# Repeated maxima matmuls sized per half step, and gate and up of the experts as three float32r products of split weights

### What is the reference?

```python
# attention, nh = 16, hd = 16
attn = einsum('bhqd,bhkd->bhqk', q, k) / sqrt(hd) + bias        # bias = slope * (key - 511)
probs = softmax(where(causal, attn, finfo.min), axis=-1)
x = x + layernorm(einsum('bhqk,bhkd->bhqd', probs, v) @ Wo)
# experts, E = 8, TOP_K = 2, H = 256, I = 512
routing_weights, expert_indices = top_k(x @ Wr + br, 2)
c = softmax(routing_weights) spread over the 8 experts
gate = einsum('bsh,ehi->besi', x, W1)
up = einsum('bsh,ehi->besi', x, W3)
y = einsum('besi,eih->besh', silu(gate) * up, W2)
x = x + layernorm(einsum('bse,besh->bsh', c, y))
```

### Which lines change?

Maxima: the constant count of repeats is gone. For each half step of attention, for the whole stage, the program estimates TensorE's own time (`half_time`), takes it from 1160 ns for each maxima unit plus 50 ns, and issues each unit as many times as the rest holds at 215 ns a repeat, at least once.

Experts: every weight of gate and up is split into a high part rounded to float32r and the rest, also float32r, and so are the turned rows. A product of 256 channels is now six float32r matmuls (high·high, high·low, low·high, two each) where it was two float32 matmuls. The split of W1 is done by VectorE during the last attention chunk, that of W3 by ScalarE (high) and VectorE (low) in the last three steps of combine. VectorE makes both parts of each tile's rows. The silu writes into the buffer of the hidden layer and so waits for its transposes.

Space: the second copies of W1 and W3 take memory, so W2 is loaded later: half of it (for the last expert a quarter) during combine, the rest after the last scatter, since the scattered rows lie in its place in a ring of four chunks. The buffers of combine and mix lie in the places of weights that aren't in use then.

```diff
-WARMING = 4
...
+            def half_time(n, b, half, before):
+
+
+                def first(m, j):
+                    return max(0, j - TPC * (m % NCH)) * P
+
+                time = 110 + (CH - first(n, b)) * 5 // 12 + (110 if b >= TPC * (n % NCH) else 0)
+                q0, q1 = max(first(*before), half * CH // 2), (half + 1) * CH // 2
+                return time + (250 + (q1 - q0) * 16 // 9 if q0 < q1 else 0)
...
                         for h in (2 * half, 2 * half + 1):
                             scores(n, b, h)
-                        for _ in PLAN.get(2 * (step0(n) + b) + half, ()):
-                            max_unit(n_max, i_max, 2 if n < WARMING else 1)
+                        units = PLAN.get(2 * (step0(n) + b) + half, ())
+                        spare = len(units) * 1160 + 50 - half_time(n, b, half, before or (n, b))
+                        for _ in units:
+                            max_unit(n_max, i_max, max(1, spare // (len(units) * 215)))
...
+            dve.wait_ge(weights_in, 16 * len(weight_loads))
+            split_weights(nc.vector, splits, high_ready, low_ready, 0)
+
+
+def split_weights(eng, splits, high_ready, low_ready, base):
+
+
+    for i, (whole, high) in enumerate(splits):
+        eng.tensor_copy(high.bitcast(F32R), whole).then_inc(high_ready, 1)
+        eng.wait_ge(high_ready, base + i + 1)
+        eng.tensor_tensor(whole.bitcast(F32R), whole, high, ALU.subtract).then_inc(low_ready, 1)
...
+        xn2 = flat_w2[:, FF // P * E * C - RING * TPC * ROW:].rearrange("p (t c) -> p t c", c=ROW)
+        tokens = kit.sb("c_tokens", [P, NT])
...
+                for dst, src in w2_loads[0][(n - 4) * 2:(n - 3) * 2] if n >= 4 else ():
+                    sp.dma_start(dst, src).then_inc(weights_in_w2, 16)
+            for s in range(RING):
+                sp.wait_ge(scattered[s], TOPK * TPC * 16 * (NCH // RING))
+            for dst, src in w2_loads[1]:
+                sp.dma_start(dst, src).then_inc(weights_in_w2, 16)
...
+                            ap=x_place[:, k, t:t + 1], axis=0), in_=xn2[:, t % (RING * TPC), :],
+                            in_offset=None).then_inc(scattered[n % RING], 16)
+            for s in range(RING):
+                pool.wait_ge(scattered[s], TOPK * TPC * 16 * (NCH // RING))
...
+            def take_highs(first, end):
+                for whole, high in splits[first:end]:
+                    nc.scalar.activation(high.bitcast(F32R), whole, ACT.Copy).then_inc(high_ready, 1)
...
+                    if n - 1 >= RING:
+                        act.wait_ge(scattered[(n - 1) % RING], TOPK * TPC * 16 * ((n - 1) // RING))
+                    norm(1, n - 1, xn2[:, ring, 0:C], x1[:, here, :], x2_ready)
...
+                if n >= NCH:
+                    take_highs(3 * (n - NCH), 3 * (n - NCH + 1))
...
+            def take_lows(first, end):
+                for i in range(first, end):
+                    whole, high = splits[i]
+                    dve.wait_ge(high_ready, split_base + i + 1)
+                    nc.vector.tensor_tensor(whole.bitcast(F32R), whole, high, ALU.subtract).then_inc(low_ready, 1)
...
+                if n > NCH:
+                    take_lows(2 * (n - NCH - 1), 2 * (n - NCH))
...
+            take_lows(2 * (STEPS_HERE - NCH - 1), len(splits))
...
+            pe.wait_ge(low_ready, low_count)
...
             def product(n, s, dst, w, expert, done):
-                for k in range(KC):
-                    last = nc.tensor.matmul(dst[s][:], xsT[s][:, k * P:(k + 1) * P], w[:, k, bass.ds(expert * FF, FF)],
-                                            start=(k == 0), stop=(k == KC - 1))
+                high, low = w
+                pairs = [(x, w[k], k) for x, w in ((xsT_high, high), (xsT_high, low), (xsT_low, high)) for k in range(KC)]
+                for i, (x, w_k, k) in enumerate(pairs):
+                    last = nc.tensor.matmul(dst[s][:], x[s][:, k * P:(k + 1) * P].bitcast(F32R),
+                                            w_k[:, bass.ds(expert * FF, FF)].bitcast(F32R),
+                                            start=(i == 0), stop=(i == len(pairs) - 1))
                 last.then_inc(done, 1)
...
-                act.wait_ge(hidden_done, n)
-                nc.scalar.activation(act_gate[:], gate_ps[s][:], ACT.Silu).then_inc(silu_done, 1)
+                act.wait_ge(h_turned, n)
+                nc.scalar.activation(hidden[:], gate_ps[s][:], ACT.Silu).then_inc(silu_done, 1)
...
-                nc.vector.tensor_copy(xsT[s][:], xT_ps[:]).then_inc(xT_copied, 1)
+                nc.vector.tensor_copy(xsT_high[s][:].bitcast(F32R), xT_ps[:]).then_inc(xT_high, 1)
+                dve.wait_ge(xT_high, n + 1)
+                nc.vector.tensor_tensor(xsT_low[s][:].bitcast(F32R), xT_ps[:], xsT_high[s][:], ALU.subtract).then_inc(
+                    xT_copied, 1)
...
-                dve.wait_ge(h_turned, n)
-                nc.vector.tensor_tensor(hidden[:], up_ps[s][:], act_gate[:], ALU.mult).then_inc(hidden_done, 1)
+                nc.vector.tensor_tensor(hidden[:], up_ps[s][:], hidden[:], ALU.mult).then_inc(hidden_done, 1)
...
-        y_sb = [kit.sb(f"m_y{s}", [P, TOPK, TPC, C]) for s in range(SLOTS)]
...
+        y_sb = [w1_sb[:].rearrange("p k n -> p (k n)")[:, s * TOPK * ONE_CHUNK:(s + 1) * TOPK * ONE_CHUNK].rearrange(
+            "p (k j c) -> p k j c", k=TOPK, c=C) for s in range(SLOTS)]
...
+        def pieces(whole, high):
+            return [(whole[:, c:c + PIECE], high[:, c:c + PIECE]) for c in range(0, E * FF, PIECE)]
+
+        early = pieces(w1_sb[:, 0, :], w1_high[:, 0, :]) + pieces(w1_sb[:, 1, :], w1_high[:, 1, :])
...
+        w3_high = kit.sb("w3_high", [P, KC, E * FF])
+        w2_sb = kit.sb("w2", [P, FF // P, E * C])
+        w2_loads = [], []
+        for e in range(E):
+            k0 = 2 if e < E - 1 else 1
+            here, src = w2_sb[:, :, e * C:(e + 1) * C], w2[e].rearrange("(k p) c -> p k c", p=P)
+            w2_loads[0].append((here[:, 0:k0], src[:, 0:k0]))
+            w2_loads[1].append((here[:, k0:], src[:, k0:]))
+        late = pieces(w3_sb[:, 0, :], w3_high[:, 0, :]) + pieces(w3_sb[:, 1, :], w3_high[:, 1, :])
```

More of the change, by code:

```diff
@@ L451, in load_k, with attention_phase @@
             eng.dma_start(dst[r0 + LAST_PART:r0 + ROWS], self.k_parts[0, g, a, :, :, tok]).then_inc(done, 16)
-def attention_phase(nc, operands, v_aug, o_dram, max_dram, table, weight_loads, weights_in):
+def attention_phase(nc, operands, v_aug, o_dram, max_dram, table, weight_loads, weights_in, splits, high_ready, low_ready):
     with ExitStack() as ctx:
@@ L758, in combine_phase @@
 def combine_phase(nc, x, wo, wr, br, eye, tri, tile_starts, o_dram, x1, xs_dram, weight, tile_expert, tile_expert_f,
-                  tile_row):
+                  tile_row, w3_high, w2_sb, w2_loads, weights_in_w2, splits, split_base, high_ready, low_ready):
     with ExitStack() as ctx:
@@ L777, in combine_phase @@
         regions = kit.sb("c_regions", [P, E])
-        o_in_sb = [kit.sb(f"c_o{s}", [P, G, CH]) for s in range(2)]
-        xn2 = kit.sb("c_xn2", [P, NT, ROW])
+        RING = 4
+        flat, flat_w2 = [w[:].rearrange("p k n -> p (k n)") for w in (w3_high, w2_sb)]
+        WIDE, NARROW = G * CH, TPC * C
+        o_in_sb = [flat[:, s * WIDE:(s + 1) * WIDE].rearrange("p (g t) -> p g t", g=G) for s in range(2)]
+        o_norm, o_nT, *y = [flat[:, 2 * WIDE + s * NARROW:2 * WIDE + (s + 1) * NARROW].rearrange(
+            "p (j c) -> p j c", j=TPC) for s in range(4)]
+        xn2 = flat_w2[:, FF // P * E * C - RING * TPC * ROW:].rearrange("p (t c) -> p t c", c=ROW)
+        tokens = kit.sb("c_tokens", [P, NT])
         recip = kit.sb("c_recip", [P, TPC, NH])
-        o_norm = kit.sb("c_o_norm", [P, TPC, C])
-        o_nT = kit.sb("c_o_nT", [P, TPC, KC * P])
-        y = [kit.sb(f"c_y{s}", [P, TPC, C]) for s in range(2)]
         x2T = kit.sb("c_x2T", [P, TPC, KC * P])
@@ L838, in combine_phase @@
         places_ready = kit.sem("c_places_ready")
-        scattered = kit.sem("c_scattered")
+        scattered = [kit.sem(f"c_scattered{s}") for s in range(RING)]
         diff_ready = kit.sem("c_diff_ready")
@@ L883, in _ @@
             pool.memset(both[:, TPC, :], 0.0)
-            pool.iota(xn2[:, :, C], [[P, NT]], base=-FAR, channel_multiplier=1, allow_small_or_imprecise_dtypes=True)
+            pool.iota(tokens[:], [[P, NT]], base=-FAR, channel_multiplier=1, allow_small_or_imprecise_dtypes=True)
             pool.iota(experts[:], [[1, E]], base=0, channel_multiplier=0, allow_small_or_imprecise_dtypes=True)
@@ L892, in _ @@
                         pool.indirect_dma_start(out=xs_dram, out_offset=bass.IndirectOffsetOnAxis(
-                            ap=x_place[:, k, t:t + 1], axis=0), in_=xn2[:, t, :], in_offset=None).then_inc(scattered, 16)
-            pool.wait_ge(scattered, TOPK * NT * 16)
+                            ap=x_place[:, k, t:t + 1], axis=0), in_=xn2[:, t % (RING * TPC), :],
```

(58 more changed lines are left out.)

### What did one profiled run look like?

How to read it: one execution, slowest core, us unless ns; L and a number is a source line. 1 busy time by engine, 2 the same in 40 slices (tenths; PEclk the granted TensorE clock), 3 DMA queues, 4 the chain that set the end, 5 groups by cost and what they waited for, 6 DMA issues and landing times. The chain is left out here.

```text
span 2361.6 us, 47506 instructions
## 1 busy us (share of the span) xinstructions
PE 2167.1 (92%) x18258; PEld 1071.7 (45%) x18259; DVE 1628.2 (69%) x2499; ACT 1395.5 (59%) x2757; POOL 200.5 (8%) x262
## 2 busy tenths in 40 slices
PE   8789999999999999999999999999979399999980
PEld 5454444344334334443334344433458266666650
DVE  5367899979678797889988889888048333333336
ACT  3315677778468787878878877877955211111115
POOL 1000000000000000000000000000006411111110
PEclk9878999989689899999989999998987599999995
DMA  7623212224322223321111310000054211111116
GB/s 260 232 75 109 67 59 76 59 68 122 92 67 67 67 67 80 84 77 49 49 40 41 87 42 14 11 7 1 7 167 137 76 42 49 45 45 45 45 40 213
DMA packets 145013, 175.85 MB, mean 74 GB/s; under 512 B 29632, under 2 KB 106960, under 8 KB 144816
## 3 DMA queue, kind: packets, MB, share of 16 engines
q1 hardware_dynamic: 134848, 152.30, 21.5%
q0 software_dynamic: 9984, 20.99, 2.8%
HBM read 81.99 MB, written 92.27 MB: 74 GB/s over the span
## 5 line engine op out<-in xcount | busy, mean ns | idle before, releaser
L721 DVE TENSOR_REDUCE a_part_max<-a_mx_ps 128x2 f32<-128x1024 f32 (+3 forms) x1152 | 1276.8, 1133 | 246.2 <-PE a_mx_ps L587 144.7
L706 ACT ACTIVATE a_p<-a_st_ps 128x512 f32<-128x512 f32 (+3 forms) x2232 | 1137.8, 564 | 418.9 <-PE a_st_ps L634 197.1
L655 PE MATMUL a_ot_ps<-a_p,a_v 128*32 128x256 f32 (+1 forms) x8704 | 708.6, 401 | 24.5 <-ACT a_o L696 24.5
L634 PE MATMUL a_st_ps<-a_q,a_k 52*128 52x512 f32 (+1 forms) x2260 | 577.4, 489 | 3.1 <-ACT a_p L706 2.9
L608 PE MATMUL a_mx_ps<-a_k,a_q 52*128 52x512 f32 (+3 forms) x2664 | 537.5, 416 | 38.7 <-POOL a_v L515 21.9
L634 PEld LDWEIGHTS a_st_ps<-a_q,a_k 52*128 52x128 f32 x2260 | 232.3, 190 | 459.7 <-ACT a_p L706 432.4
L655 PEld LDWEIGHTS a_ot_ps<-a_p,a_v 128*32 128x32 f32 x8704 | 177.8, 110 | 352.5 <-issue 189.9
L608 PEld LDWEIGHTS a_mx_ps<-a_k,a_q 52*128 52x128 f32 x2664 | 268.8, 199 | 75.3 <-DVE a_part_max L721 45.2
L1315 ACT ACTIVATE e_act_gate<-e_gate_ps 128x512 f32<-128x512 f32 x71 | 42.4, 597 | 338.8 <-PE e_gate_ps L1259 338.8
L1346 DVE TENSOR_TENSOR e_hidden<-e_up_ps,e_act_gate 128x512 f32<-128x512 f32 x71 | 49.1, 691 | 184.9 <-PE e_up_ps L1259 184.9
L519 POOL DMA_DIRECT2D maxima<-a_max_turned x32 | 23.6, 739 | 1370.7 <-DVE a_max_turned L738 1333.0
(11 more groups left out here) (139 smaller groups left out, 1193.1 us busy)
## 6 DMA issues: line engine op xcount, KB each, us to landing
table_x<-a_zeros SPq DMA_DIRECT2D x37, 1032.0 KB, 6.3
w<-L_ffn_W SPq DMA_DIRECT2D x24, 512.0 KB, 4.0
e_xs<-table_x SPq DMA_DIRECT2D x71, 129.0 KB, 2.3
q_parts<-p_parts SPq DMA_DIRECT2D x16, 512.0 KB, 3.6
k_parts<-p_parts SPq DMA_DIRECT2D x16, 512.0 KB, 3.1
a_q<-q_parts SPq DMA_DIRECT2D x64, 128.0 KB
a_k<-k_parts SPq DMA_DIRECT2D x64, 128.0 KB
o_heads<-a_o SPq DMA_DIRECT2D x32, 256.0 KB, 4.7
```

Source lines behind the costliest of these rows:

```text
L634: last = nc.tensor.matmul(bank[:, q0:CH], k_sb[rows, hp, k0:k0 + P].bitcast(F32R), q_sb[n % SLOTS_Q][rows, hp, q0:CH].bitcast(F32R), start ...
L655: last = nc.tensor.matmul(ot_ps[32 * h:32 * h + 32, q0:q1], v_sb[:, b, VW * h:VW * h + 32], probs[s % SLOTS_P][:, h, q0:q1], start=(b == 0 ...
L706: nc.scalar.activation(probs[s % SLOTS_P][:, h, q0:CH], scores_bank(s * HPG + h)[:, q0:CH], ACT.Exp).then_inc(probs_ready, 1)
L721: nc.vector.tensor_reduce(part_max[:, :, hp, j, kc], mx_ps[m % 2][:, :, 0:width], AX.X, ALU.max).then_inc(max_reduced, 1)
```

### What were the times without the change?

| | before |
|---|---|
| median of 3 runs | 2346.39 us (2343.15 to 2347.06) |
| profiled execution, own time | 2363.46 us |
| its span | 2361.6 us |
| TensorE matmul busy | 2167.1 us (92%) |
| TensorE weight loads busy | 1071.7 us (45%) |
| VectorE busy | 1628.2 us (69%) |
| ScalarE busy | 1395.5 us (59%) |
| one weight load of 128x128 in the down product (mean) | 190 ns |

### Did it help?

The edit saved 2.9% of the run time.

| | before | after |
|---|---|---|
| median of timed runs | 2344.77 us (4 runs) | 2275.89 us (4 runs, 2275.29 to 2277.60) |
| ratio, with 95% interval | | 0.9714 (0.9688 to 0.9741) |
| profiled execution, own time | 2363.46 us | 2275.29 us |
| its span | 2361.6 us | 2273.5 us |

The kernel became 68.9 us faster. The profiled execution of before lies 19 us above its median, so the two profiles differ by 88.1 us: the trace shows some 19 us more of a gain than the medians do.

A forecast was written before the change was run, and what follows sets the result against it. The prediction took TensorE alone to bound the experts stage, with attention losing time to half clock. It summed 60 - 2 - 8 - 2 + 30 = 78 us, to 2268 us, with 2222 to 2308 as the range.

The forecast's parts named there:

- the 10 us of costs in front of it: Before the experts: about 8 us for fetching W2 late plus 2 us for the splits in combine's tail.
- Gate and up as six float32r matmuls, 60 us less: Experts: six matmuls take 1.29 us in place of 1.71, saving 0.42 us twice a tile, 60 us over 71 tiles.
- the price of one float32r matmul of 512 columns: Experts: 0.215 us at full clock, from a pair that took 0.43 us where the clock was 0.50.
- the forecast's step that loads of 190 ns hide: Experts: weight loads of 190 ns just hide behind float32r matmuls of 215 ns.
- The longer waits for the silu and the second part of the rows, 2 us: Experts: these waits should just fit behind up and the down product; 2 us allowed.
- Fetching the rest of W2 after the last scatter, 8 us: Before the experts: about 2.2 MB of W2, fetched only after the last scatter, adds about 8 us of path.
- The splits in combine, 2 us: Combine's tail: the splits mostly lie beside GpSimd's scatters and cost 2 us.
- Attention, 45 us back and 15 lost, net 30 us: Attention: repeats recover 45 of some 70 us lost to half clock, and cost 15 us of TensorE time.
- the step of the prediction that named the waits for a full VectorE as the cause: Attention: half clock follows stretches where VectorE is full and TensorE waits; about 180 us at half clock cost some 70.
- The strongest way to a slower kernel: Attention repeats fill TensorE-limited half steps without holding the clock, experts' weight loads don't hide: about 2375 us; slower 0.05.

### Why was the prediction right, and which of its terms were off?

**The main cause.** Two separate parts make up the 68.9 us (2344.77 to 2275.89). The experts stage went from 416.2 to 377.9 us, 38.3 us, because a tile takes 5.27 us of TensorE's time in place of 5.82. The rest is attention, which after its first 100 us no longer falls to half clock: the new count of repeats alone, put into the kernel before, took it from 2353.01 to 2318.18 us (ratio 0.986, 0.981 to 0.992) with a granted clock of 1.00 in place of 0.95 there. The float32r products alone, with the old count of repeats, gave 2305.28 us (ratio 0.979, 0.974 to 0.985), with attention at 0.96.

**Faster, and by about how much: right.** The forecast was 78 us; it was 68.9. That they lie so close is in part luck: the experts stage gained 38.3 us where 58 were forecast (60 for the products less 2 for waits), and the 10 us of costs in front of it (8 for a late fetch of weights, 2 for splits) didn't show, which gave half of that back.

**Gate and up as six float32r matmuls, 60 us less: the mechanism was right, the size was not.** TensorE alone bounds the stage before and after, so what its matmuls lose the stage loses. The step that failed is the price of one float32r matmul of 512 columns. It was taken as half of what a pair on the two halves of the array took at half clock, 0.43 / 2 = 0.215 us. At half clock that reading holds: in the very first gate of the experts after the change two matmuls start in 0.85 us (1832.57 to 1833.42 us), 0.427 each, at a granted clock of 0.50. TensorE's timeline after, and the window around it:

```profile
1832.57 1.05 PE L1316 MATMUL e_gate_ps<-w,e_xsT_high 128*128 x2
1833.42 1.05 PE L1316 MATMUL e_gate_ps<-w_high,e_xsT_low 128*128 x2
```

```profile
1831.00:1834.00 3.00, 2.45 (x6) 1.97 (x7) 0.85 (x4) 0.00 (x0) 0.00 (x0) 0.50 0.03 8
```

At full clock they start every 0.233 us, and the first of gate and the first of up, each behind float32 instructions, take 0.33 and 0.32 us to the next. So the twelve of a tile take 2.98 us and not 12 x 0.215 = 2.58. Of these 0.40 us ten spacings of 0.233 make 0.18 and the two first ones 0.22. The transposes of the hidden layer gave 0.08 us back (up starts 0.36 us after them, before 0.44), and so a tile saves 5.82 - 5.27 = 0.55 us where 0.84 were forecast. The trace of before had it at full clock too, in the first maxima:

```profile
133.04 1.19 PE L608 MATMUL a_mx_ps<-a_k,a_q 52*128 52x512 f32 x8
134.06 0.29 PE L587 MATMUL a_mx_ps<-a_mask 64*128 64x128 bf16 x4
```

Four pairs of 512 columns in 1.02 us are 0.255 each, not 0.215; inside that row the pairs start at 133.04, 133.35, 133.59 and 133.82 us, the first 0.31 before the next and the others 0.23 to 0.24, as in the experts after. A price read at one clock and scaled to the other should have been held against such a row. The cause isn't the weight load: in a kernel that loads 64 columns in place of 128 for four of the six matmuls (134 ns in place of 188) the matmuls kept their 0.47 us for two, and the stage its 377.9 us. So the forecast's step that loads of 190 ns hide held. What does set the 0.233 us was not settled. The Trainium skill, TensorE: Matmul & The Clock Gate, section Back-to-back issue gap, puts the isolated gap of a matmul of N columns at N / 1.2 ns cold (half clock) and N / 2.4 + 2.5 ns warm (full clock), which for 512 columns is an estimate of 427 and 216 ns. The first agrees with the 0.427 us here; the second doesn't, as 0.233 us was measured for float32r, and the measurement decides.

**The longer waits for the silu and the second part of the rows, 2 us: right.** The table of waits has no wait of TensorE's matmuls between 1850 and 2190 us; at most some 0.05 us stand between the down product and the next gate in some tiles (1956.92 to 1958.69 us is 1.77, eight instructions at 0.215 are 1.72).

**Fetching the rest of W2 after the last scatter, 8 us: wrong, 0.2 us.** About 2.2 MB of the down product's weights come late. From the last scatter to the first transpose of the experts it took 13.1 us in place of 12.9. The forecast added the fetch to the path as if nothing were there to cover it. But between the two stages GpSimd idled 7.41 us before and 7.54 after, with or without a fetch. The loads were issued 2.8 us after the last scatter and moved 251 GB/s on average over the next 10 us:

```profile
1819.00:1829.00 10.00, 0.00 (x0) 0.00 (x0) 0.00 (x0) 1.28 (x1) 0.20 (x1) 0.50 0.79 251
```

That gap could be read in the trace of before, as the idle time ahead of the first instruction of the next stage. Why the gap is there no run tests.

**The splits in combine, 2 us: about nothing in this pair, and not settled.** Combine took 142.6 us before and 142.4 after, but 149.1 in the changed kernel with the old count of repeats and 145.0 in the kernel before with the new count, where combine's code is that of before. The clock of combine differs among them (0.76, 0.79, 0.73, 0.73), so a difference of 2 us doesn't show.

**Attention, 45 us back and 15 lost, net 30 us: the net was about right, the place was not.** The medians leave 68.9 - 38.3 = 30.6 us for it, and alone the new rule gave 35 us; the profiled pair, whose execution of before lay 19 us above its median, shows 48.7. How much was won back and how much lost was not measured apart. The reading that about 180 us of attention run at half clock was right: 150 us after the first 100 us of the stage and 38 in them. The forecast put the drops behind stretches in which VectorE is full and TensorE waits for it. Its rows don't show that: VectorE is full at full clock (24.87 of 25 us from 850 us on, clock 1.00), and the slow window is an earlier one. In the trace of before each of the nine drops that begin after 170 us begins within 1.2 us of the moment at which ScalarE copies a chunk's output, so at a boundary of chunks; some 20 more boundaries pass without a drop. TensorE's waits there, after the first 100 us of attention, before and then after (total us, times, longest):

```profile
PE a_ot_ps L655 <- ACT a_o L696: 23.7, 27, 1.4
PE a_mx_ps L608 <- DVE a_part_max L721: 8.5, 27, 0.6
```

```profile
PE a_ot_ps L664 <- ACT a_o L707: 17.5, 27, 1.4
PE a_mx_ps L617 <- DVE a_part_max L732: 0.5, 3, 0.2
```

In the new rule most half steps still issue a unit once; 57 half steps near the boundaries of chunks, where the narrow scores leave TensorE little to do and the next chunk isn't ready, get 3 or 4 issues. With those alone the kernel took 2270.70 us (2269.43 to 2274.35), at least as fast as with all of them, and after 325 us its clock fell once, for 3 us. With only the 50 early half steps of two units it took 2312.66 us (2293.56 to 2319.87), and the clock dropped in several places after 850 us. So the step of the prediction that named the waits for a full VectorE as the cause was aimed at the wrong place, except for the first 325 us, where the kernel with the boundary repeats alone still lost its clock. How much of the 30 us the repeats earned is less sure. The changed kernel without any repeats took 2288.19 us (2281.81 to 2300.06): some 17 us of the way from the old count (2305.28) come with dropping the doubled units of the first four chunks, with intervals that overlap, and some 12 to 17 us with the repeats at the boundaries.

One drop of before, at the boundary near 606 us. TensorE's timeline, then windows of 2 us with the granted clock as third column from the right:

```profile
600.17 0.29 PE L587 MATMUL a_st_ps<-a_mask 64*128 64x128 bf16 x4
601.53 0.50 PE L608 MATMUL a_mx_ps<-a_k,a_q 52*128 52x512 f32 x2 [1.07 <-DMA a_q<-q_parts]
...
606.94 0.67 PE L655 MATMUL a_ot_ps<-a_p,a_v 128*32 128x256 f32 x8 [0.82 <-ACT a_o L696]
```

```profile
604.00:606.00 2.00, 1.89 (x16) 0.90 (x15) 2.00 (x3) 1.80 (x5) 0.00 (x0) 1.00 0.24 82
606.00:608.00 2.00, 1.18 (x12) 0.62 (x12) 1.83 (x2) 1.38 (x3) 0.59 (x2) 0.85 0.21 64
608.00:610.00 2.00, 2.00 (x14) 0.54 (x14) 1.19 (x1) 1.09 (x2) 0.42 (x1) 0.50 0.97 337
```

TensorE idles 1.07 us for the next chunk's queries and 0.82 us for ScalarE's copy, and from about 607 us on the clock is 0.50, for 51 us. After the change the same boundary has eight maxima matmuls in place of two, twice; the first wait is gone, the second is 0.61 us, and the clock stays 1.00:

```profile
597.62 1.18 PE L617 MATMUL a_mx_ps<-a_k,a_q 52*128 52x512 f32 x8
...
600.20 1.19 PE L617 MATMUL a_mx_ps<-a_k,a_q 52*128 52x512 f32 x8
...
603.82 0.64 PE L664 MATMUL a_ot_ps<-a_p,a_v 128*32 128x256 f32 x8 [0.61 <-ACT a_o L707]
```

The Trainium skill, TensorE: Matmul & The Clock Gate, section A second HAM failure mode: psum-queue depth-cycling, tells of a kernel whose short idle times between groups of matmuls let the clock fall again and again, so that the throughput and not the single matmul suffers; the drop shown here agrees with it.

**The strongest way to a slower kernel** was that the repeats fill half steps in which TensorE is the limit and don't hold the clock, while weight loads hold the float32r products to the old pace. Neither came. The repeats cost little: from the transpose of the maxima of one chunk to that of the fourth after it (896.5 to 1081.7 us, at full clock) it took 185.2 us with them, and 184.4 in the kernel without any repeats (901.3 to 1085.7 us). The repeats of the early half steps with two units cost more: the kernel with the boundary repeats alone finished its first eight chunks at 587.4 us and the full change at 592.0, though the former had been at half clock for some 50 us more.

### What carries over to other kernels?

Look for the clock's drops where a pipeline turns over, not where it is evenly busy: filling at most two half steps a chunk with harmless repeats held full clock from 325 us to the end of attention near 1671 us but for one drop of 3 us, and repeats in the early half steps brought no gain in time that shows. A kernel that loses its clock at chance places shows it in the spread of its times as well (before 2335.73 to 2347.06 us, after 2275.29 to 2277.60). Before adding a transfer to a sum as path, look for the idle time that is already there; and take the price of a matmul from rows at the clock that it will have, the first of a group apart from those behind it.

### What did the runs show of the hardware?

- A float32r matmul of 128 rows and 512 columns starts every 0.427 us at half clock and every 0.233 us at full clock, so twice the clock gave 1.83 times the rate. Shorter weight loads don't change it. At full clock the first of six behind float32 instructions takes 0.33 us to the next.
- A float32 product of 256 columns shows as two instructions, and at full clock one of them starts every 0.215 us (in the down product at 1957.14, 1957.36, 1957.57 and 1957.79 us); one of 512 columns also shows as two, every 0.429 us (gate of before). So here a float32 product of 128 rows and 512 columns took 0.86 us, and three float32r matmuls in its place 0.75.
- A weight load of 64 columns took 134 ns and one of 128 columns 188: half the columns saved 54 ns.
- All nine drops of the clock after 170 us in the trace of before began within 1.2 us of a wait of TensorE of 0.81 to 0.94 us. With the repeats these waits are mostly 0.60 us, with less idle time around them, and in the trace after no boundary past 190 us has a drop. The length of one wait doesn't decide it: the longest, 1.4 us near 1664 us in the trace of before, was followed by none.
